# Input graphs loaded ahead of later weights, GpSimd's subtractions cut into 128 columns, and new lists of orders and zero products

### Which function is being tuned?

```python
x, adj      # (16, 512, 128) float32, (16, 512, 512) int32; two graphs a core
# four layers; each is a graph attention on LayerNorm(x), added to x,
# and then a second block, added to x as well
# gnn:  wh = LN(x) @ W;  s = wh @ a_left, t = wh @ a_right
#       score = leaky(s_i + t_j), masked by adj; prob = softmax_j(score)
#       out = prob @ wh   (elu after layers 0 and 2; 4 heads in layer 3)
# layer 0, second block: Mamba-2 (in projection, 4-tap convolution, silu,
#       chunked state space product, gate, RMS norm, W_out, W_lin)
# layers 1, 2, 3, second block: mixture of 8 experts, top 2 chosen,
#       hidden width 128, 512, 512; all 8 experts are computed and weighted
```

### What was edited?

Four things. SyncE issues x of both graphs and then both adjacency matrices ahead of everything but the first layer's graph weights; the 12 transfers of the later layers' graph weights go behind Mamba's 15. GpSimd's products and subtractions over 384 or 512 columns go in pieces of 128, with the same semaphore counts. FILL has other numbers. ORDER is another list on every engine, with the same steps.

```diff
         if 2 <= k < 2 + TAPS:
             if k == 2:
                 pool.wait_ge(loaded, 16 * len(loads))
-            nc.gpsimd.tensor_tensor(w_tap[:, k - 2, :], w_xbc[:, :], w_tap[:, k - 2, :], ALU.mult).then_inc(prep, 1)
+            for c in range(CC):
+                part = slice(c * P, (c + 1) * P)
+                ins = nc.gpsimd.tensor_tensor(w_tap[:, k - 2, part], w_xbc[:, part], w_tap[:, k - 2, part], ALU.mult)
+            ins.then_inc(prep, 1)
...
-            nc.gpsimd.tensor_tensor(wcl[:, tap, :], w_tap[:, tap, :], wch[:, tap, :].bitcast(F32), ALU.subtract).then_inc(prep, 1)
+            for c in range(CC):
+                part = slice(c * P, (c + 1) * P)
+                ins = nc.gpsimd.tensor_tensor(wcl[:, tap, part], w_tap[:, tap, part], wch[:, tap, part].bitcast(F32), ALU.subtract)
+            ins.then_inc(prep, 1)
...
-        ins = nc.gpsimd.tensor_tensor(w.w1l[l][:, e, :], w.w1_raw[l][:, e, :], w.w1h[l][:, e, :].bitcast(F32), ALU.subtract)
-        if l > 0:
-            ins = nc.gpsimd.tensor_tensor(w.w2l[l][:, e, :, :], w.w2_raw[l][:, e, :, :], w.w2h[l][:, e, :, :].bitcast(F32),
-                                          ALU.subtract)
+        for c in range(chunks[l]):
+            part = slice(c * P, (c + 1) * P)
+            ins = nc.gpsimd.tensor_tensor(w.w1l[l][:, e, part], w.w1_raw[l][:, e, part], w.w1h[l][:, e, part].bitcast(F32), ALU.subtract)
+            if l > 0:
+                ins = nc.gpsimd.tensor_tensor(w.w2l[l][:, e, c, :], w.w2_raw[l][:, e, c, :], w.w2h[l][:, e, c, :].bitcast(F32),
+                                              ALU.subtract)
...
             for b in range(B):
                 sp.dma_start(env.X[:, b * N:(b + 1) * N].rearrange("p (t d) -> p t d", d=D), x_in[b]).then_inc(env.x_loaded[b], 16)
-                load_gnn(sp, b)
+                if b == 0:
+                    load_gnn(sp, 0)
+            for b in range(B):
                 sp.dma_start(env.adj_in[:, b, :, :], adj[b]).then_inc(env.adj_loaded[b], 16)
             load_mamba(sp)
+            load_gnn(sp, 1)
             load_moe(sp)
...
 FILL = {
-    "Z": [[6, 0], [6, 2], [12, 0], [0, 5]],
-    "XT": [[12, 1], [2, 0], [0, 0], [0, 5]],
-    "TRANS": [[[0, 4, 0, 2], [1, 5, 0, 2]], [[3, 1, 1, 2], [1, 3, 1, 3]], [[3, 1, 2, 1], [6, 1, 1, 1]], [[0, 0, 1, 0], [1, 3, 0, 0]]],
-    "experts XT": [[1, 0], [2, 0], [2, 0]],
-    "choice": [[2, 0], [4, 0], [3, 0]],
-    "state XT": [1, 3],
-    "conv": [1, 0],
-    "mix": [4, 0, 1, 2, 3, 0, 1, 0],
-    "gated": [0, 1, 2, 0, 5, 1, 1, 0],
+    "Z": [[12, 1], [12, 3], [1, 1], [1, 5]],
+    "XT": [[8, 2], [2, 1], [0, 0], [0, 6]],
+    "TRANS": [[[4, 7, 0, 0], [1, 0, 10, 5]], [[1, 1, 0, 2], [0, 1, 4, 1]], [[4, 3, 0, 2], [6, 2, 1, 2]], [[0, 1, 0, 0], [1, 2, 0, 0]]],
+    "experts XT": [[0, 5], [0, 0], [0, 3]],
+    "choice": [[7, 4], [8, 0], [0, 0]],
+    "state XT": [0, 3],
+    "conv": [0, 4],
+    "mix": [2, 0, 3, 0, 0, 1, 0, 0],
+    "gated": [0, 0, 0, 1, 1, 2, 4, 0],
 }
...
 ORDER = {
     "tensor": """
-        gnn set-up 0 0 0, gnn 0 0 2, gnn 0 1 2, gnn 0 0 4, gnn set-up 0 0 1, mamba set-up 0 0 1, gnn 0 0 7-8, gnn 0 1 4,
...
+        gnn set-up 0 0 0, gnn 0 0 2, gnn 0 1 2, gnn 0 0 4, gnn 0 0 7-9, gnn 0 1 4, gnn 0 0 10-11, gnn 0 1 7-8, gnn 0 0 12,
+        gnn 0 1 9, mamba set-up 0 0 1, gnn 0 0 13, gnn 0 1 10, gnn 0 0 14, gnn 0 1 11-13, mamba xT 0 0, gnn 0 1 14, mamba dt 0 0,
...
     "gpsimd": """
-        mamba set-up 0 0 0, gnn set-up 0 0 0, gnn 0 0 0, mamba set-up 0 0 2, gnn 0 1 0, mamba set-up 0 0 3-5,
-        mamba set-up 0 0 7-8, mamba rstd 0 0, weights 0 0 0, mamba set-up 0 0 9-10, mamba rstd 1 0, mamba bias 0 0,
...
+        gnn set-up 0 0 0, gnn 0 0 0, gnn 0 1 0, mamba set-up 0 0 0, mamba set-up 0 0 2-5, mamba set-up 0 0 7, mamba rstd 0 0,
+        mamba set-up 0 0 8-10, mamba bias 0 0, mamba rstd 1 0, mamba inputs 0 0, mamba grow 0 1, weights 0 0 0, mamba inputs 0 1,
...
```

More of the change, by code:

```diff
@@ L1697 @@
[L1697 to L1714, removed]
@@ L1715 @@
-        gnn 3 1 21, moe 2 0 9-10, gnn 3 1 22, weights 2 0 7, gnn 3 1 23, moe 2 0 11, gnn 3 1 24, moe 2 0 7, moe 2 0 12-13,
-        gnn 3 1 25-26, moe 2 0 14, gnn 3 1 27, moe 2 0 15, gnn 3 1 28, moe 2 0 16-19, gnn 3 1 30, moe 2 0 20, gnn 3 1 31,
-        moe 2 0 21-33, moe 2 1 3, moe 2 0 34, moe 2 1 4, moe 2 0 35-39, moe 2 1 7, moe 2 0 40, moe 2 1 8-9, moe 2 0 41,
+        gnn set-up 0 0 0, gnn 0 0 2, gnn 0 1 2, gnn 0 0 4, gnn 0 0 7-9, gnn 0 1 4, gnn 0 0 10-11, gnn 0 1 7-8, gnn 0 0 12,
+        gnn 0 1 9, mamba set-up 0 0 1, gnn 0 0 13, gnn 0 1 10, gnn 0 0 14, gnn 0 1 11-13, mamba xT 0 0, gnn 0 1 14, mamba dt 0 0,
@@ new lines @@
+        mamba conv 0 0, mamba sums 0 0, mamba conv 0 1-2, mamba z 0 0, gnn set-up 0 0 1, mamba z 0 1, mamba xT 1 0,
+        mamba inputs 0 0, mamba dt 1 0, mamba conv 1 0, mamba carry 0 0, mamba inputs 0 1, mamba mix 0 0, mamba conv 1 1,
+        mamba inputs 0 2, mamba sums 1 0, mamba carry 0 1, mamba project 0 0, mamba mix 0 1, mamba carry 0 2, mamba conv 1 2,
+        mamba square 0 0, mamba z 1 0, mamba inputs 0 3, mamba z 1 1, mamba mix 0 2, mamba inputs 1 0, mamba project 0 1,
+        mamba square 0 1, mamba mix 0 3, mamba project 0 2, mamba inputs 1 1, mamba square 0 2, mamba mix 1 0, mamba inputs 1 2,
@@ new lines @@
+        mamba carry 1 0, mamba project 0 3, mamba carry 1 1, mamba square 0 3, mamba mix 1 1, mamba inputs 1 3, mamba carry 1 2,
+        mamba project 1 0, mamba square 1 0, mamba mix 1 2, mamba project 1 1, mamba square 1 1, mamba project 1 2,
+        mamba square 1 2, mamba mix 1 3, gnn 1 0 2, mamba project 1 3, mamba square 1 3, gnn 1 0 4, gnn 1 0 7-8, gnn 1 1 2,
+        gnn 1 0 9-10, gnn 1 1 4, gnn 1 0 11, gnn 1 1 7-8, gnn 1 0 12, gnn 1 1 9, gnn 1 0 13, gnn 1 1 10, gnn 1 0 14,
+        gnn 1 1 11-13, moe 0 0 2, gnn 1 1 14, moe 0 0 3, moe 0 0 7, moe 0 0 6, moe 0 0 8-10, moe 0 1 2-3, moe 0 0 11, moe 0 1 6,
@@ new lines @@
+        moe 0 0 12-15, moe 0 1 7-8, moe 0 0 16, moe 0 1 9, moe 0 0 18, moe 0 1 10-12, gnn 2 0 2, moe 0 1 13-15, gnn 2 0 4,
+        moe 0 1 16, gnn 2 0 7-9, moe 0 1 18, gnn 2 0 10-11, gnn 2 1 2, gnn 2 0 12, gnn 2 1 4, gnn 2 0 13-14, gnn 2 1 7-12,
+        moe 1 0 2, gnn 2 1 13, moe 1 0 7, moe 1 0 3, moe 1 0 8-9, gnn 2 1 14, moe 1 0 10, moe 1 0 6, moe 1 0 11-22, moe 1 1 2,
+        moe 1 0 23-28, moe 1 1 3, moe 1 0 29-39, moe 1 1 6-7, moe 1 0 40, moe 1 1 8-9, moe 1 0 41-42, moe 1 1 10-13, moe 1 0 44,
@@ new lines @@
+        moe 1 1 14-18, gnn 3 0 2, moe 1 1 19, gnn 3 0 4, moe 1 1 20-21, gnn 3 0 7, moe 1 1 22, gnn 3 0 8, moe 1 1 23-24,
+        gnn 3 0 9, weights 2 0 0, moe 1 1 25-26, weights 2 0 1, moe 1 1 27, weights 2 0 2, moe 1 1 28-29, gnn 3 0 10,
+        weights 2 0 3, moe 1 1 30, gnn 3 0 11-12, moe 1 1 31-32, gnn 3 0 13, moe 1 1 33, gnn 3 0 14, moe 1 1 34-35,
+        weights 2 0 4, gnn 3 0 15, moe 1 1 36-38, gnn 3 0 16, moe 1 1 39-42, gnn 3 0 17, moe 1 1 44, gnn 3 0 18-21, gnn 3 1 2,
+        weights 2 0 5, gnn 3 0 22, gnn 3 1 4, gnn 3 0 23, weights 2 0 6, gnn 3 0 24, gnn 3 1 7-8, gnn 3 0 25-26, gnn 3 1 9,
@@ new lines @@
+        gnn 3 0 27, gnn 3 1 10, gnn 3 0 28, gnn 3 1 11-12, gnn 3 0 30-31, gnn 3 1 13-16, weights 2 0 7, gnn 3 1 17-19, moe 2 0 3,
+        gnn 3 1 20, moe 2 0 4, moe 2 0 8, gnn 3 1 21, moe 2 0 9, gnn 3 1 22, moe 2 0 10, gnn 3 1 23, moe 2 0 11, gnn 3 1 24,
+        moe 2 0 7, moe 2 0 12-15, gnn 3 1 25-26, moe 2 0 16, gnn 3 1 27, moe 2 0 17, gnn 3 1 28, moe 2 0 18-20, gnn 3 1 30,
+        moe 2 0 21, gnn 3 1 31, moe 2 0 22-36, moe 2 1 3, moe 2 0 37, moe 2 1 4, moe 2 0 38-40, moe 2 1 7-9, moe 2 0 41,
@@ L1720 @@
     "scalar": """
[L1721 to L1737, removed]
-        gnn 2 1 16, moe 1 0 11-21, moe 1 1 2, moe 1 0 22-23, weights 1 0 7, moe 1 0 24-36, moe 1 1 4, moe 1 0 37-38,
@@ L1739 @@
-        moe 1 1 7-18, weights 2 0 0, moe 1 1 19, gnn 3 0 3, moe 1 1 20, gnn 3 0 5, moe 1 1 21-22, gnn 3 0 7, moe 1 1 23-26,
-        weights 2 0 1, gnn 3 0 8, moe 1 1 27, weights 2 0 2, moe 1 1 28-30, gnn 3 0 12, moe 1 1 31, gnn 3 0 13, moe 1 1 32-33,
-        gnn 3 0 14, moe 1 1 34-35, gnn 3 0 15, moe 1 1 36-37, weights 2 0 3, moe 1 1 38, gnn 3 0 16-20, gnn 3 1 3, gnn 3 0 21,
-        gnn 3 1 5, gnn 3 0 22-23, gnn 3 1 7, gnn 3 0 24-26, weights 2 0 4, gnn 3 0 27-28, gnn 3 1 8, gnn 3 0 30, gnn 3 1 12-13,
@@ L1743 @@
-        weights 2 0 5, gnn 3 1 14-15, weights 2 0 6, gnn 3 1 16-19, moe 2 0 3, gnn 3 1 20, moe 2 0 8, moe 2 0 5, gnn 3 1 21,
-        moe 2 0 9, gnn 3 1 22, moe 2 0 10, weights 2 0 7, gnn 3 1 23, moe 2 0 11, gnn 3 1 24-25, moe 2 0 12-13, gnn 3 1 26-27,
-        moe 2 0 14-16, gnn 3 1 28, moe 2 0 17-19, gnn 3 1 30, moe 2 0 20-32, moe 2 1 3, moe 2 0 33-36, moe 2 1 5, moe 2 0 37-39,
-        moe 2 1 8-39
+        gnn set-up 0 0 0, gnn 0 0 3, gnn 0 0 5, gnn 0 1 3, gnn 0 0 7-9, gnn 0 1 5, gnn 0 0 10, gnn 0 1 7, gnn 0 0 11-12,
@@ new lines @@
+        mamba set-up 0 0 1, gnn 0 1 8, gnn 0 0 13, gnn 0 1 9-10, gnn 0 0 16, mamba set-up 0 0 3, gnn 0 1 11-12,
```

(65 more changed lines are left out.)

26 lines of the change are left out of this document (11 added, 15 removed).

### Where does the old version spend its time?

One profiled execution on the slowest core, in us unless ns is written; L12 is line 12 of the kernel. 1 busy time (PEld: TensorE's weight loads), 2 busy tenths in 40 slices (PEclk: granted clock), 3 DMA queues, 4 the chain that ended last, 5 costly groups with the idle time before them and its releaser, 6 DMA issues.

```text
span 534.5 us, 7742 instructions; the slowest of 8 cores (521.1 to 534.5 us)
## 1 busy us (share of the span) xinstructions
PE 448.1 (84%) x2404; PEld 322.6 (60%) x2404; DVE 393.0 (74%) x947; ACT 341.4 (64%) x644; POOL 145.9 (27%) x174
## 2 busy tenths in 40 slices
PE   4068889979789797866979999999877799999995
...
DVE  2058864555676788877697898999889838998785
...
PEclk9559996967999898979999999999998999999999
DMA  7630020110052542000121023422000021102110
...
DMA packets 31672, 30.19 MB, mean 56 GB/s; under 512 B 6240, under 2 KB 21344, under 8 KB 31632
## 3 DMA queue, kind: packets, MB, share of 16 engines
...
## 4 chain that ended last, share of the span: by engine, by line
PE 52%; DVE 21%; issue 8%; ACT 7%; DMA 4%; SPq 3%; POOL 3%; DVEq 0%; ACTq 0%; POOLq 0%
PE bank L706 5%; PE bank L718 5%; PE bank L708 5%; PE bank L707 4%; PE bank L720 4%; PE bank L719 4%; PE bank L67 3%; PE bank L413 2%; DVE score L307 2%; PE bank L423 2%; DVE hl L638 2%; DVE m_scaled_y L617 2%; DVE xn_rows L271 2%; DVE score L301 2%; ACT score L234 2%
## 5 line engine op out<-in xcount | busy, mean ns | idle before, releaser
L554 ACT ACTIVATE m_h<-bank,m_b 128x512 f32<-128x512 f32 x144 | 98.1, 688 | 16.2 <-PE bank L708 13.4
L638 DVE TENSOR_TENSOR hl<-m_h,hh 128x512 fp32r<-128x512 f32 x128 | 93.0, 736 | 17.5 <-ACT m_h L554 15.1
L553 ACT ACTIVATE hh<-bank,m_b 128x512 fp32r<-128x512 f32 x96 | 66.5, 692 | 32.5 <-DVE hl L638 11.0
L718 PE MATMUL bank<-hh,w2h 128*128 128x512 f32 x128 | 52.5, 410 | 5.4 <-DVE hl L638 5.2
L706 PE MATMUL bank<-m_xh,w1h 128*128 128x512 f32 x128 | 53.4, 417 | 3.6 <-ACT m_h L554 2.6
L67 PE MATMUL bank<-zero_tile 128*128 128x512 bf16 x156 | 50.1, 426 | 6.9 <-DVE g_z_least L301 3.0
L708 PE MATMUL bank<-m_xh,w1l 128*128 128x512 f32 x128 | 50.9, 398 | 0.0
L720 PE MATMUL bank<-hh,w2l 128*128 128x512 f32 x128 | 50.8, 397 | 0.0
L719 PE MATMUL bank<-hl,w2h 128*128 128x512 f32 x128 | 50.6, 395 | 0.0
L707 PE MATMUL bank<-m_xl,w1h 128*128 128x512 f32 x128 | 50.3, 393 | 0.0
L216 ACT COPY probT<-bank 128x512 f32<-128x512 f32 x56 | 32.7, 587 | 26.2 <-PE bank L413 26.0
...
## 6 DMA issues: line engine op xcount, KB each, us to landing
...
```

What stands on the lines that cost most here:

```text
L553: nc.scalar.activation(hh[:, n % HR, :], ps(env.h_bank[use]), ACT.Gelu, bias=w.b1[l][:, g:g + 1])
L554: nc.scalar.activation(h[:, n % HB, :], ps(env.h_bank[use]), ACT.Gelu, bias=w.b1[l][:, g:g + 1]).then_inc(drained, 1)
L638: nc.vector.tensor_tensor(hl[:, n % HR, :], h[:, n % HB, :], hh[:, n % HR, :].bitcast(F32), ALU.subtract)\
L718: nc.tensor.matmul(y, w.w2h[l][:, e, c, :], hh[:, n % HR, :], start=c == 0, stop=False)
```

### What were the times without the change?

| what | value |
| --- | --- |
| time, median of 3 runs | 534.49 us (532.53 to 535.19) |
| the profiled execution's own time | 536.6 us |
| span of the slowest core in the profile | 534.5 us (the 8 cores: 521.1 to 534.5) |
| TensorE busy | 448.1 us, 84% |
| VectorE, ScalarE, GpSimd busy | 393.0, 341.4, 145.9 us |
| products with the tile of zeros | 156, 50.1 us |

### What happened to the run time?

New time over old: 0.9379, so faster.

The changed kernel took 500.91 us (median of 4 runs, 500.09 to 503.5) beside 534.84 us for the kernel before: a ratio of 0.9379 (95% interval 0.9314 to 0.9444), 33.9 us less. The prediction said 518 us, range 509 to 526; the direction is right and the size is half of what was measured.

What follows compares the result with a forecast made beforehand. The prediction took the start to be bound by a wait unrelated to arithmetic: graph 1's reciprocal root on GpSimd behind Mamba's weights. Sum: 534.5 - 18 + 1.5 = 518 us, range 509 to 526.

Steps and rivals of the forecast that it cites:

- Graph 1's x lands early and its transpose runs at about 13 us: 18 us off: Front, first attention: graph 1's statistics end by 8 to 9 us, its transpose moves from 30.8 to about 13 us; about 18 us off.
- GpSimd's wait behind Mamba's weights is the cause, and the change takes both causes away: Front: graph 1's reciprocal root waits behind Mamba's weights until 26.5 us, TensorE idles 16.28 us; earlier x and new order cure it.
- A shift at 30.8 us should arrive nearly whole; 1 to 2 us back: First attention to the end: no second point fixed by loads; adjacency matrices and set-up meeting the attention cost 1 to 2 us.
- Pieces cost GpSimd some 20 us of busy time; GpSimd has slack, so I give this no weight: GpSimd's 32 subtractions in pieces of 128 columns: about 640 ns more each, some 20 us busy time, counted as nothing.
- For the new orders and some 20 more zero products I count 0 on average: up to 5 us either way: New orders and zero products, whole kernel: 0 on average, up to 5 us either way, since the clock may rise or fall.
- The way to the other side that the prediction named: Earlier attention pushes Mamba's set-up onto the chain, clock low in layers behind: all 17 us lost, 538 us; slower 0.03.

### Why was the prediction right in direction and half in size?

The prediction had 518 us, and the changed kernel took 500.91 us beside 534.84 us. The main cause of the gain is that the first attention no longer waits for transfers that it does not need. In the traces Mamba begins 24.0 us earlier (41.3 against 65.3 us, medians over the cores), of which 22.5 us are idle time of TensorE (31.6 us before, 9.1 us after); Mamba and the second attention give back 3.9, and so 20.1 of the 34.1 us are there at the first expert product. With the new loads and the new lists up to the second attention alone Mamba began 20.6 us earlier and the kernel took 523.96 us beside 535.56 us, and with these taken out of the changed kernel 525.85 us instead of 500.91. The second cause is cutting GpSimd's rows: alone 530.85 beside 540.63 us, and with the rows whole again the changed kernel took 517.24 us. These two together took 512.25 us beside 536.51 us; the later lists and the new zero products give the last 11 us.

- **"Graph 1's x lands early and its transpose runs at about 13 us: 18 us off."** Right in size for this step: 12.70 us after, 18.1 us earlier on the slowest cores. The first attention gained more, 24.0 us at Mamba's first transposes: the first score came at 16.90 us instead of 39.03, 22.1 us earlier.
- **"GpSimd's wait behind Mamba's weights is the cause, and the change takes both causes away."** Incomplete: another wait stood right beside this one. With the new loads and only the reciprocal root moved, the transpose ran at 12.68 us and the kernel took 533.44 us beside 535.56 us, nothing that can be measured. ScalarE then stood until 34.05 us at the cast of a later layer's weights, ahead of a step of the first attention, and TensorE until 27.72 us at a set-up whose transfers the new order of loads had moved back. In the kernel before, the cast ended its own wait at 29.89 us and TensorE's transposes started at 30.80 us: two gates nearly level, of which the prediction named only the later one. The new lists move all three out of the way, so the number stood, but the reason given for it was one of three.
- **"A shift at 30.8 us should arrive nearly whole; 1 to 2 us back."** Too kind. 3.9 us are given back up to the first expert product in the changed kernel, and with the first attention's loads and lists alone 8.7 us (6.0 in Mamba and the second attention, 2.7 in layer 1's experts) by the third attention. Transfers and set-up that meet the attention, the reason given, are not it: in Mamba and the second attention of the changed kernel TensorE was idle for 11.0 us (11.8 before), and its granted clock was 0.90 (0.95 before).
- **"Pieces cost GpSimd some 20 us of busy time; GpSimd has slack, so I give this no weight."** This is the step that failed most. The cost was a little low (26.4 us more for these subtractions, 28.3 us in all), and it does not matter; the term that was put at nothing is the gain, about 10 us with the pieces alone and 16 us in the changed kernel. VectorE and GpSimd shut each other out for a whole instruction. Before, a normalization that took 339 ns by itself took 893 ns on average when a GpSimd instruction of 300 ns or more ran beside it, and a subtraction of hl (the low part of the experts' hidden values) took 1,004 instead of 687 ns; after, 500 and 774 ns (means over all 8 cores, worked out from the instructions of the two traces). At the third attention's normalization four of them took 4.97 us beside whole rows and 1.73 us beside pieces. The stretch that holds this attention took 43.4 to 44.3 us in every kernel with whole rows and 38.0 to 39.9 us in every kernel with pieces; core by core 41.7 to 45.0 and 37.9 to 41.1 us, whatever the lists. The page before had the sign of it, a mean of 736 ns for hl, where the median is 686 ns and the longest 1,789 ns:

```profile
L638 DVE TENSOR_TENSOR hl<-m_h,hh 128x512 fp32r<-128x512 f32 x128 | 93.0, 736 | 17.5 <-ACT m_h L554 15.1
...
L638 DVE TENSOR_TENSOR hl<-m_h,hh x128: 657/686/1789, 258.1 to 527.0; 128x512 fp32r<-128x512 f32 x128
```

- **"For the new orders and some 20 more zero products I count 0 on average: up to 5 us either way."** Mis-sized: 11.3 us together (500.91 against 512.25 us). With the old lists behind the second attention the changed kernel took 514.64 us, no less than with the old zero products as well (512.25 us), so the new zero products alone gain nothing there. The new lists with the old zero products had a ratio of 0.948 to the kernel before where the old lists had 0.957, so these lists alone gain some 5 us, and the new zero products on them another 5. The fourth attention took 52.3 to 53.9 us in every kernel with the new lists and 56.7 to 57.7 us in every kernel with the old ones. The zero products fit the lists they were set for: with the old loads and the old lists up to the second attention, Mamba and the second attention took 109.6 us with the new numbers and 102.7 us with the old ones, GpSimd's rows in pieces in both, TensorE idle for 11.9 and 11.6 us and its clock at 0.87 and 0.95.
- **The clock.** Between 20 and 40 us it was granted at 0.52 before, after a long wait of TensorE, and at 1.00 after. That is part of the gain in the first attention and was not in the sum. The way to the other side that the prediction named, the clock low in the layers behind, came true in part, in Mamba and the second attention (0.90 instead of 0.95). Its number has a slip: all 17 us given back makes 535 us and not the 538 us that stand there.

The Trainium skill, on the page "SBUF — State Buffer", section "Who interferes with whom", says that VectorE and GpSimd contend for one pair of ports when VectorE's instruction runs in a mode that uses two ports or has two inputs in SBUF (the on-chip memory of the engines), and that whichever issues first holds the pair for its whole instruction while the other fully blocks. The traces agree that the one stands while the other works: four normalizations of 339 ns each took 4.94 us in the kernel before, beside four of GpSimd's rows that started 1.22 us apart.
